# A graph attention layer behind a SAGE layer: a_s as the 129th column of the projection with W_gat instead of products of one column

## The edit

The weights W_gat get a 129th column, a copy of `Wa[:, 0]` that VectorE makes once before layer one. The projection multiplies each node tile with all 129 columns at once; the separate product with `Wa[:, 0:1]` goes away. As 4 x 129 columns are more than one 512-column half bank holds, three tiles of a group stand in the half bank `HP` and the fourth in that of `YT`, where the turned y of the group had been. ScalarE saves a group of four with four activations instead of two (`H` and `a_s` of the fourth tile, `a_s` of the three, `H` of the three), and `a_s` now comes ahead of `H`.

```diff
--- before.py
+++ after.py
@@ -117,7 +117,8 @@
         WiT = sb("WiT", [D, D])
         WoT = sb("WoT", [D, D])
         WrT = sb("WrT", [D, D])
-        Wg = sb("Wg", [D, D])
+        Wg_all = sb("Wg", [D, D + 1])
+        Wg = Wg_all[:, 0:D]
         att_cols = sb("att_cols", [D, 2])
         bc = sb("bc", [P, 4, D])
         x5T = sb("x5T", [D, 5, P])
@@ -432,7 +433,7 @@
             by_rows(sp, X[:, :, :], xv, s_ld["x"])
             for k, w in enumerate((W_in, W_out, W_root)):
                 sp.dma_start(Wst[k][:, :], w).then_inc(s_ld["w"], 16)
-            sp.dma_start(Wg[:, :], W_gat).then_inc(s_ld["w"], 16)
+            sp.dma_start(Wg, W_gat).then_inc(s_ld["w"], 16)
             for k, r in enumerate((att_src, att_dst)):
                 sp.dma_start(att_cols[:, k:k + 1], r.rearrange("(d a) -> d a", a=1)).then_inc(s_ld["att"], 16)
             for k, r in enumerate((b_in, b_out, b_gat, b_root)):
@@ -690,10 +691,12 @@
                         save_arow(2 * (c - NC + 2))
                         save_arow(2 * (c - NC + 2) + 1)
                     act.wait_ge(s_h5, c + 1)
-                    act.activation(H[:, lo:hi, 0:D], HP[c % 2].rearrange("p (k j) -> p k j", j=128)[:, 0:hi - lo, :], ACT.Copy
-                                   ).then_inc(s_h5s, 1)
-                    act.activation(a_s[:, lo:hi], YT[c % 2][0:P].rearrange("p (k j) -> p k j", j=128)[:, 0:hi - lo, 126], ACT.Copy
-                                   ).then_inc(s_as, 1)
+                    three = HP[c % 2][:, 0:3 * (D + 1)].rearrange("p (k j) -> p k j", j=D + 1)[:, 0:min(3, hi - lo), :]
+                    if hi - lo == 4:
+                        act.activation(H[:, hi - 1, 0:D], YT[c % 2][0:P, 0:D], ACT.Copy)
+                        act.activation(a_s[:, hi - 1:hi], YT[c % 2][0:P, D:D + 1], ACT.Copy)
+                    act.activation(a_s[:, lo:min(lo + 3, hi)], three[:, :, D], ACT.Copy).then_inc(s_as, 1)
+                    act.activation(H[:, lo:min(lo + 3, hi), 0:D], three[:, :, 0:D], ACT.Copy).then_inc(s_h5s, 1)
                 save_arow(4)
                 act.wait_ge(s_arows, 5)
                 act.wait_ge(s_h5s, NC)
@@ -949,6 +952,7 @@
                                            op0=ALU.mult, op1=ALU.add).then_inc(s_mis, 1)
 
                 V.tensor_copy(Wa_wide[:, :], Wa[:, 1:2].broadcast_to([D, P])).then_inc(s_wide, 1)
+                V.tensor_copy(Wg_all[:, D:D + 1], Wa[:, 0:1]).then_inc(s_wide, 1)
                 onehots(0)
                 for t in range(T + LAG):
                     for g in range(NG):
@@ -1354,7 +1358,7 @@
             pe.wait_ge(s_ld["w"], 64)
             pe.wait_ge(s_start, 2)
             for k, w in enumerate((*Wst, Wg)):
-                ins = M.transpose(AI[:, k * D:(k + 1) * D], w[:, :], ident[:, :])
+                ins = M.transpose(AI[:, k * D:(k + 1) * D], w[:, 0:D], ident[:, :])
             ins.then_inc(s_wt, 1)
             pe.wait_ge(s_start, G)
             pe.wait_ge(s_wts, 1)
@@ -1491,17 +1495,18 @@
                     lo, hi = QUADS[c]
                     pe.wait_ge(s_y5Ts, c + 1)
                     ge(pe, s_h5s, c - 1)
+                    if c == 0:
+                        pe.wait_ge(s_wide, 2)
                     for t in range(lo, hi):
-                        M.matmul(HP[c % 2][:, (t - lo) * D:(t - lo + 1) * D], yT[:, t * P:(t + 1) * P], Wg[:, :], start=True, stop=True)
-                        ins = M.matmul(YT[c % 2][0:P, (t - lo) * 128 + 126:(t - lo) * 128 + 127], yT[:, t * P:(t + 1) * P], Wa[:, 0:1],
-                                       start=True, stop=True)
+                        o = HP[c % 2][:, (t - lo) * (D + 1):(t - lo + 1) * (D + 1)] if t < lo + 3 else YT[c % 2][0:P, 0:D + 1]
+                        ins = M.matmul(o, yT[:, t * P:(t + 1) * P], Wg_all[:, :], start=True, stop=True)
                     ins.then_inc(s_h5, 1)
 
                 def a_d_rows(c):
                     c0, w = CHUNKS[c]
                     if c == 0:
                         pe.wait_ge(s_acc, NC * (LAST_SUMS + 1))
-                        pe.wait_ge(s_wide, 1)
+                        pe.wait_ge(s_wide, 2)
                     pe.wait_ge(s_y5Ts, c + 1)
                     ge(pe, s_arows, c - 1)
                     M.matmul(OP[c % 2][0:P, 0:w], Wa_wide[:, :], yT[:, c0:c0 + w], start=True, stop=True).then_inc(s_arow, 1)
@@ -1625,7 +1630,7 @@
                     if j:
                         pe.wait_ge(s_h5s, 3 * j)
                     for i in range(5):
-                        M.matmul(bank[2][0:P, i * D:(i + 1) * D], x5T[:, i, :], Wg[:, :], start=True, stop=True)
+                        M.matmul(bank[2][0:P, i * D:(i + 1) * D], x5T[:, i, :], Wg, start=True, stop=True)
                         ins = M.matmul(bank[2][0:P, 5 * D + 2 * i:5 * D + 2 * i + 2], x5T[:, i, :], Wa[:, :], start=True, stop=True)
                     ins.then_inc(s_h5, 1)
                     for i0, i1 in ((0, 4), (4, 5)):
```

## The computation

```python
h = x @ W                      # W_gat, 128 x 128
a_s = h @ att_src
a_d = h @ att_dst
e = leaky_relu(a_s[src] + a_d[dst], 0.2)
e = exp(e - seg_max[dst])
alpha = e / (denom[dst] + 1e-16)
out = segment_sum(h[src] * alpha[:, None], dst) + bias
x = layernorm(x + out)
```

## Baseline

| what | value |
|---|---|
| time, median of 3 runs | 527.46 us (526.98 to 530.27) |
| profiled execution: time / span | 528.43 us / 526.5 us |
| mean granted TensorE clock | 0.961 |
| TensorE matmul busy | 470.2 us (89%) |
| TensorE weight load busy | 400.4 us (76%) |
| VectorE busy | 457.2 us (87%) |
| ScalarE busy | 228.8 us (43%) |
| GpSimd busy | 27.8 us (5%) |

### Profiler output for the unedited kernel

The page is one execution under the profiler, slowest core; times in us unless marked ns, Lnnn a source line. Parts: engine busy times, 40 slices in busy tenths (PEclk is TensorE's granted clock), DMA queues, the critical chain, the costliest instruction groups (busy, mean ns, idle before and its releaser), DMA issues. The chain is left out here.

```text
span 526.5 us, 12537 instructions
## 1 busy us (share of the span) xinstructions
PE 470.2 (89%) x5277; PEld 400.4 (76%) x5277; DVE 457.2 (87%) x798; ACT 228.8 (43%) x510; POOL 27.8 (5%) x39
## 2 busy tenths in 40 slices
PE   2337999889989999999999999999799999999992
PEld 1216987677777878777887876586699999999992
DVE  5969899999999989989989995785888989898943
ACT  1244697666666656666666673136930000000000
POOL 2420000000000000000000000121000101010100
PEclk9857999999999999999999999999799999999997
DMA  9311466546546466554565552006254644636101
GB/s 193 83 29 62 128 158 187 159 128 173 141 133 181 127 169 131 142 180 135 154 131 156 152 165 63 1 14 237 65 188 126 182 155 129 209 107 208 49 1 29
DMA packets 109742, 67.91 MB, mean 129 GB/s; under 512 B 82718, under 2 KB 105981, under 8 KB 109681
## 3 DMA queue, kind: packets, MB, share of 16 engines
q1 hardware_dynamic: 108890, 65.58, 44.8%
q10 hardware_dynamic: 310, 0.83, 0.5%
q0 software_dynamic: 480, 0.64, 0.5%
HBM read 24.07 MB, written 22.49 MB: 88 GB/s over the span
## 5 line engine op out<-in xcount | busy, mean ns | idle before, releaser
L902 DVE TENSOR_TENSOR window_space<-iota_b,window_space 128x2560 bf16<-128x2560 bf16 x125 | 185.5, 1484 | 3.3 <-PE bank L1410 3.0
L1547 PEld LDWEIGHTS bank<-H,AT 125*125 125x125 f32 x1250 | 141.1, 190 | 0.7 <-issue 0.2
L1547 PE MATMUL bank<-H,AT 125*125 125x129 f32 x1250 | 141.0, 276 | 0.0
L644 ACT ACTIVATE AT<-bank 128x625 bf16<-128x625 f32 x125 | 88.3, 707 | 95.4 <-PE bank L1410 95.2
L1420 PE MATMUL bank<-AT,parts 125*128 125x125 bf16 x1875 | 123.6, 218 | 0.6 <-ACT sums_in L667 0.6
L1090 DVE SCALAR_TENSOR_TENSOR AT<-sums_out,p_big,AR 125x625 f32<-125x625 f32 x125 | 102.4, 866 | 9.8 <-PE bank L1547 8.3
L1420 PEld LDWEIGHTS bank<-AT,parts 125*128 125x128 bf16 x1875 | 106.5, 97 | 2.2 <-issue 1.2
L1410 PEld LDWEIGHTS bank<-window_space 128*128 128x128 bf16 x1250 | 70.1, 99 | 44.3 <-issue 21.9
L1410 PE MATMUL bank<-window_space 128*128 128x125 bf16 x1250 | 81.8, 212 | 16.9 <-DVE window_space L902 15.4
L1433 PE MATMUL bank<-AR,parts 125*128 125x500 bf16 (+1 forms) x252 | 58.4, 354 | 0.1
L915 DVE TENSOR_TENSOR all_rc<-all_rc,AT 125x625 uint16<-125x625 uint16 x120 | 57.7, 481 | 0.6 <-ACT AT L644 0.6
(11 more groups left out here) (156 smaller groups left out, 350.5 us busy)
## 6 DMA issues: line engine op xcount, KB each, us to landing
counts_t<-AT SPq DMA_DIRECT2D x25, 800.0 KB, 3.4
AR<-counts_t SPq DMA_DIRECT2D x25, 800.0 KB, 4.8
X<-in_x_dram SPq DMA_DIRECT2D x1, 1400.0 KB
out_dram<-S SPq DMA_DIRECT2D x5, 280.0 KB
S<-in_src_dram ACTq DMA_DIRECT2D x1, 360.9 KB
S<-in_dst_dram SPq DMA_DIRECT2D x1, 360.9 KB
flat_keys<-S ACTq DMA_DIRECT2D x1, 360.9 KB
AR<-counts_t SPq DMA_TRANSPOSE x12, 5.5
```

The lines of the kernel that those rows point to most:

```text
L644: act.activation(at[t % 4][:, :, g * w:(g + 1) * w].rearrange("p h (w l) -> p h w l", l=WN), slots(BP, 128).rearrange("p w (l h) -> p h w ...
L902: V.tensor_tensor(all_hots[:, n % 2].rearrange("p i w k h -> p (i w) k h"), iota_b[:, :, :].rearrange("p (a k) h -> p a k h", a=1).broadca ...
L1547: ins = M.matmul(bank[g % 4][0:P, i * FS5:i * FS5 + D + 1], Vs[n % SLOTS][:, i, :], H[:, h, :], start=False, stop=(h == T - 1 and i in (2, ...
```

## On the chip

The kernel needs nearly the same time, 0.46% less.

| | before | after |
|---|---|---|
| time, median (lowest to highest) of 20 runs each | 527.66 us (525.66 to 530.27) | 525.82 us (522.98 to 526.96) |
| ratio after/before (95% interval) | | 0.9954 (0.9938 to 0.9970) |
| profiled execution: time / span | 528.43 / 526.5 us | 525.09 / 523.3 us |
| mean granted TensorE clock | 0.961 | 0.959 |
| TensorE matmul busy | 470.2 us, 5277 products | 465.3 us, 5227 products |

The kernel is faster by 0.5%: 1.84 us by the medians, 2.4 us by the ratio, 3.2 us between the spans of the two profiled executions. The ratio rests on all executions and not on the middle one.

The account below looks back on a forecast made before the run. It took TensorE as nearly always busy between the layers, statistics and copies setting the pace in the middle; 0.88 us (first group), 1.98 us (last 9 tiles) and 0.15 us (a_s before H) made about 3.0 us: 524.4 us, range 522.7 to 527.0.

Parts of the forecast that it names:

- A one-column pass costs as much as one of 129 columns: Projection between the layers: four equal passes of 0.11 us a tile, two of them removed, 5.5 us for 25 tiles.
- How much of the 5.5 us lies on the path: Between the layers: first group in full (0.88 us), little of groups 1 to 3, last 9 tiles in full (1.98 us).
- the middle: Groups 1 to 3 between the layers: statistics, power, normalization and copies set the pace, so savings become longer waits; little counted.
- The last term: End of the projection: 0.22 us from the last tile's passes, and an estimated 0.15 us from a_s ahead of H.
- four activations a group instead of two stay hidden: ScalarE between the layers: the additional activations cost perhaps 0.15 us a group, mostly hidden by waits.
- Layer two keeps its length, so the gain should reach the end: Layer two: its length is unchanged, so the roughly 3.0 us gained between the layers should show in the total.
- strongest way to the other side: TensorE, 353 to 362 us: longer waits lower its clock, costing 5 to 6 us, about 530 us; slower by over 1%: 0.04.

## Review

### Why the prediction was partly right

The prediction said 524.4 us, 3.0 us under the kernel before, with a range of 522.7 to 527.0 us; the median came out at 525.82 us, inside the range and 1.84 us under the kernel before (2.4 us by the ratio of 0.9954). The main cause of the gain is the one it named: TensorE does 50 weight loads and passes fewer between the layers, and with these passes put back nothing of the gain is left (528.02 us). Two of its steps missed, in opposite directions: the passes shortened the path by more than it counted (3.56 us and not 3.0), and the clock of TensorE did not stay as it was. That the number lies so near is in part luck.

**A one-column pass costs as much as one of 129 columns: right.** Before, four passes a tile took 0.44 us; after, the eight passes of a group take 0.88 us, 0.11 us each. The load of the 125-column node tile stands ahead of either pass. The Trainium skill, "TensorE: Matmul & The Clock Gate", section "LDWEIGHTS (loading the stationary operand)", says that a load takes a time that goes by the columns of the stationary operand at 1.2 per ns, whatever the contraction depth; for 125 columns that is an estimate of 104 ns, and the 110 ns of the trace agree. That the load sets the step is argued from this agreement; the traces show that 1 and 129 columns cost the same, and that a pass of 500 columns in the same stretch takes 0.42 us (four between 359.81 and 361.49 us with the clock at 1.00). With the one-column products put back behind those of 129 columns, all else as after, the kernel took 528.02 us against 527.22 us for the kernel before (ratio 1.0023, 0.9996 to 1.0050). So the removed passes are the cause of the gain, and neither the layout nor the copies are. A whole group came out a little under the forecast, 0.81 us for 0.88 us: the 16 passes of before took 1.66 us and not 1.76 us.

**How much of the 5.5 us lies on the path: sized too low, 3.0 us for 3.56 us.** With TensorE's clock held at full speed by unused products in its waits, the stretch from the first load for W_gat to the maximum of a_s took 23.99 us in the kernel before and 20.43 us in the kernel after. The term that was too small is the middle. The prediction counted 0.88 us of the first group and little of groups 1 to 3. The turning of group 4 came 1.69 us earlier (12.49 us behind the first load instead of 14.18 us). Of this, 0.88 us is the earlier end of the group's normalization, and 0.81 us was slack in the trace of before. There VectorE finished the group's first two tiles at 357.39 us and ScalarE the last two just ahead of 357.81 us, where VectorE's next instruction had waited for them; TensorE turned the group at 358.69 us only, as it still had the projection of group 3 to do. In the kernel after at full clock ScalarE finished its two tiles at 357.00 us and the turning began at 357.10 us. The lines of before, and then of after at full clock:

```profile
356.79 0.60 DVE L1010 TENSOR_SCALAR X<-X,mv,rstd 125x128 f32<-125x128 f32 x2
357.81 0.35 DVE L990 SCALAR_TENSOR_TENSOR X<-bank,deg_out,X 125x128 f32<-125x128 f32 x1 [0.43 <-ACT X L672]
...
358.69 0.63 PE L1487 MATMUL bank<-ident,X 125*128 125x125 f32 x4
```

```profile
356.12 0.88 ACT L673 ACTIVATE X<-X,shift,rstd 125x128 f32<-125x128 f32 x2 [1.43 <-DVE shift L1010]
...
357.10 0.62 PE L1496 MATMUL bank<-ident,X 125*128 125x125 f32 x4 [0.15 <-issue]
```

A wait for a copy ahead of the projection does not mean that the projection is off the path: what comes behind it in the queue can still hang on its length. The two full groups behind that gave 0.81 and 0.82 us, a little under the 0.88 us of the forecast, and the last projection starts 3.39 us earlier.

**The last term: too large.** The last tile's own two passes and a_s ahead of the copy to H were put at 0.22 + 0.15 us; from the start of the last projection to the maximum it went from 1.05 to 0.88 us, 0.17 us. In the kernel after, ScalarE was still at the copy of a row of a_d (367.45 to 368.04 us) when the product came, and a_s started at 367.94 us. That four activations a group instead of two stay hidden was right within 0.15 us: with the passes put back and the four activations kept, the stretch was 24.12 us, 0.13 us longer than before.

**"Layer two keeps its length, so the gain should reach the end": this step failed.** It took the granted clock as unchanged, and the prediction kept the clock's fall only as its strongest way to the other side, with a chance of 0.04 for a kernel slower by over 1%. In the profiled execution of the kernel after the fall did come: TensorE's waits were 0.46, 1.22 and 0.68 us, where before they had been 0.53 and 0.74 us, the clock was 0.69 of full speed in 356 to 360 us and 0.52 in 360 to 364.5 us, that is the 1.2 GHz level of the two for most of it, and the stretch took 23.37 us where it takes 20.43 us at full clock. That is 2.94 us given back, and not the 5 to 6 us that the prediction feared: it had some six us of passes at half clock, and only the turning and the projection of group 4, the turning of group 5 and four row passes of 500 columns ran in it, 3.6 us of work at full clock.

**What the prediction did not see is that layer two had such a stretch to lose.** In the kernel before, TensorE stands still for 2.55 us ahead of layer two, the clock falls, and the first 250 products take 29.99 us instead of 27.53 us. In the profile of after they take 27.53 us, behind a wait of the same length. In those two executions the fall only changed its place: 2.94 us paid between the layers, 2.92 us (2.46 us, and 0.46 us in the two products ahead of them) saved at layer two, so that the passes' 3.56 us remain but for 0.3 us of other differences.

**Over many executions it is open which kernel pays more for the clock.** Unused products in both places, which keep the clock at 1.00 from 345 to 500 us, brought the kernel before to 525.62 us (1.87 us under its time on the same chip, ratio 0.9957) and the kernel after to 522.06 us (5.16 us under the kernel before, ratio 0.9909, four executions). By the medians the low clock thus costs the kernel before 1.9 us and the kernel after 5.16 - 1.84 = 3.3 us, so that the change would win 3.3 us by its passes and lose 1.4 us more by the clock. By the ratios it costs 2.3 and 2.4 us, an even exchange, with 2.5 us won by the passes. The intervals of the ratios reach 0.8 to 1.8 us to either side, so the times do not decide between the two. Both put the passes at 2.5 us or more, and the traces at full clock show 3.56 us.

**Why single executions spread over 4 us.** The mean granted clock of every execution orders most of them. Of 36 executions of the kernel before on two chips, the seven at a clock of 0.966 took 524.46 to 525.97 us (middle 525.83), the 21 at 0.960 or 0.961 had their middle at 527.33 us and the eight at 0.957 or 0.958 at 529.3 us. Of the kernel after, the three at 0.963 to 0.969 took 522.98 to 523.24 us and the 17 at 0.957 to 0.960 took 524.14 to 526.96 us. Executions at the highest clock differ by 525.83 - 523.00 = 2.8 us, without any unused products. Where in the execution the clock fell is known for the profiled ones alone, and the mean takes in the start of the kernel too, where the clock was low in every profile (0.66 to 0.74 in 30 to 60 us). Not all of the spread is the clock's of these two places: in the eight profiles the first load for W_gat starts anywhere from 344.01 to 346.05 us.

**What lets the clock fall.** Unused products between the layers alone kept the clock at 1.00 there, and the kernel after took 523.70 us; it fell at layer two instead. Unused products ahead of layer two alone kept it there; then it fell between the layers, in the kernel before as well (528.06 us in that execution), whose waits of 0.52 and 0.74 us had not let it fall in the profile without these products. In eight profiles the clock never fell in a place whose waits were filled, and fell in exactly one place in each of the six that had an unfilled place. That the fall follows waits of TensorE is shown; which short wait it follows in a given execution is not. Nor does it come at once: twice it came 1.3 to 1.4 us after the wait of 2.55 us ahead of layer two had ended. The Trainium skill, "TensorE: Matmul & The Clock Gate", Part 1, "What's actually happening", describes it as a throttle that is on by default and released by activity, and says that how many slow products a kernel sees differs from run to run with the phase. The runs agree that it differs: in three profiles the low stretch lasted about 7 us and cost 2.9 to 3.3 us, in the other three it lasted half of that and cost 1.7 us, and either size occurred in both places. Open as well: the kernel after with products ahead of layer two alone took 524.21 us, 1.6 us less than without by the medians and 0.6 us by the ratios, where its profile shows no low clock to save at layer two; that may be noise, or some of its executions have falls in both places, and no profile caught one.

### What to carry to other kernels

A product of one column cost as much here as one of 129 columns of the same stationary operand, so fold it into the wider product: here 50 passes of 0.11 us, 5.5 us in all, of which 3.56 us lay on the path. When work is taken off TensorE, look where it will wait instead and which level of the clock it will find behind that, and look for a low stretch elsewhere in the profile, as the fall may move there or away from it. To tell a removed instruction's worth from the clock's, fill TensorE's waits with unused products in both kernels and compare these two.

### What the runs showed of the hardware

A pass of one column and one of 129 columns took the same 0.11 us with 125 stationary columns, and one of 500 columns 0.42 us.

Work added to TensorE made the kernel faster: 21 unused products of 500 columns took the kernel after from 525.82 to 522.06 us (four executions, all under the fastest of 20 without them), and 16 took the kernel before from 527.49 to 525.62 us (ratio 0.9957, 0.9938 to 0.9975). Waits of TensorE of 0.5 to 1.2 us between busy stretches were enough, in some executions, for a fall to the lower clock level that cost up to 3.3 us.
